# Routing tokens to experts in a two-layer mixture-of-experts kernel: rows gathered by token index, and tiles made of two expert halves

## What was changed

Rows are no longer scattered by expert. The fronts are stored by token in a DRAM buffer `xd` with plain DMAs. A routed slot is split into a half-tile index (72 of them) and a row in it (128). VectorE builds one-hot rows of the half-tile index, scaled by the token's number, GpSimd one-hot rows of the row; 64 products of the two on TensorE, summed in PSUM, give a table with the token of each slot. From it GpSimd gathers, for each tile, two halves of 128 rows into SBUF, up to four tiles ahead, and SyncE transposes from SBUF. Slots without a token read one zero row. Expert regions are padded to 128 rows, so 72 halves make 36 tiles, and the two halves of a tile each have their own weights: the first product is 48 matmuls of 128 columns in place of 24 of 256, the GELU 8 activations of 128 columns in place of 4 of 256, the bias add 2 operations in place of 1; the second product keeps 24 matmuls of 256 columns. Besides: the scaling of the layer norm in the fronts moves from VectorE to ScalarE; the first layer loads and splits most weights later; the split weights are written to DRAM in 18 pieces between the routed tiles; in the second layer the last router product stands behind the first shared tiles.

```diff
 TR = 256
 NB = 4
 BT = NB * NT
-NTILE = NM * TOK * 2 // TR + E - 1
-CAPR = NM * TOK + TR
-XROWS = E * CAPR + TR
+TU = 128
+NTILE = (NM * TOK * 2 // TU + E) // 2
+CAPR = NM * TOK
+NTHR = NM * TOK // TU
+NHALF = 2 * NTILE
+NCOL = NM * NT
+NOROW = NM * TOK // 2
+FLOOR = 12582912.0
 
 SX = 64.0
 SW = 64.0
...
-                                 zero[:, :, :]).then_inc(zp.sem, 16)
+                row = M * 4 * 128 + (1 if M >= NM // 2 else 0)
+                sp.dma_start(xd[row:row + 512, :].rearrange("(j p) w -> p j w", p=128),
+                             xhl(f).rearrange("p j l d -> p j (l d)")).then_inc(xd_st[f % 2].sem, 16)
 
             def load_tile(r):
-                n, i = divmod(r, NTILE)
-                if i == 0:
-                    for M in range(NM):
-                        sp.wait_ge(sc[M].sem, sc[M].at(n))
-                    sp.wait_ge(zp.sem, zp.at(n))
-                    if n == 0:
-                        sp.wait_ge(zdum.sem, zdum.at(0))
...
-                        sp.wait_ge(mm1_ps.sem, mm1_ps.at(shared_at(1, 1, 1)))
-                if i >= 4:
+                sp.wait_ge(xr_ld[r % 4].sem, xr_ld[r % 4].at(r // 4))
+                if r >= 4:
                     sp.wait_ge(mm1_ps.sem, mm1_ps.at(routed_at(r - 4)))
-                row = sp.value_load(tab[0:1, 2, i:i + 1], min_val=0, max_val=XROWS - TR)
-                sp.dma_start_transpose(xT(r).rearrange("p l c t -> p (l c) t"), xg[bass.ds(row, TR), :])\
-                  .then_inc(xt_ld[r % 4].sem, 16)
+                sp.dma_start_transpose(xT(r).rearrange("p h l c t -> p (h l c) t"),
+                                       xr(r).rearrange("p h w -> p (h w)")).then_inc(xt_ld[r % 4].sem, 16)
 
             def store_tile(r):
...
                 sp.dma_start(yg[i * TR:(i + 1) * TR, :].rearrange("(t p) d -> p t d", p=128), ybuf(r))\
                   .then_inc(y_st[r % 2].sem, 16)
 
+            def spill_expert(e):
+                at = slice(e * WE // 2, (e + 1) * WE // 2)
+                sp.dma_start(sp_hi[:, at], ov_hi[:, at]).then_inc(spill.sem, 16)
+                sp.dma_start(sp_lo[:, at], ov_lo[:, at]).then_inc(spill.sem, 16)
+
             def routed(n):
                 for i in range(NTILE + 3):
                     r = n * NTILE + i
+                    if n == 0 and i == 3:
+                        sp.wait_ge(w_lo.sem, w_lo.at(NU))
+                        sp.dma_start(b2[:, :], consts_in[:, C_B2:C_BLK]).then_inc(c_b2.sem, 16)
+                        sp.dma_start(csc[:, :], consts_in[:, C_BLK:C_END]).then_inc(c_sc.sem, 16)
+                    if n == 0 and i >= 6 and i % 3 == 0 and i // 3 - 2 < NU:
+                        spill_expert(i // 3 - 2)
                     if i < NTILE:
                         load_tile(r)
                     if i >= 3:
@@ -434,19 +447,17 @@
             for M in range(1, NM):
                 load_x(M)
             sp.wait_ge(dve_c.sem, dve_c.at(0, 4))
-            sp.dma_start(xg[E * CAPR:XROWS, :].rearrange("(p t) c -> p t c", t=2), zero[:, :, :])\
-              .then_inc(zdum.sem, 16)
+            sp.dma_start(xd[NOROW:NOROW + 1, :], zero[0:1, :]).then_inc(zdum.sem, 16)
             for M in range(NM):
-                front_transpose(0, M)
-                load_weights(M + 1)
-            load_weights(NU)
-            sp.wait_ge(w_lo.sem, w_lo.at(NU))
-            sp.dma_start(b2[:, :], consts_in[:, C_B2:C_BLK]).then_inc(c_b2.sem, 16)
-            pads(0)
-            sp.wait_ge(sc[6].sem, sc[6].at(0))
-            sp.dma_start(csc[:, :], consts_in[:, C_BLK:C_END]).then_inc(c_sc.sem, 16)
-            sp.dma_start(sp_hi, ov_hi[:, :]).then_inc(spill.sem, 16)
-            sp.dma_start(sp_lo, ov_lo[:, :]).then_inc(spill.sem, 16)
+                front_out(0, M)
+                if M == 0:
+                    load_weights(1)
+                elif M == 3:
+                    load_weights(2)
+                elif M >= 5:
+                    load_weights(M - 2)
+            for k in range(6, NU + 1):
+                load_weights(k)
             routed(0)
 
...
@@ -525,14 +536,30 @@
                 pool.wait_ge(ln_ve.sem, ln_ve.at(f))
                 pool.tensor_tensor(f_rs[f % 2], f_ve[f % 2], neg_half, ALU.pow).then_inc(ln_rs.sem, 1)
 
-            def scatter(n, M):
-                f = n * NM + M
-                pool.wait_ge(rt.sem, rt.at(2 * n + M // NB))
-                for j in range(NT):
-                    for k in range(2):
-                        pool.indirect_dma_start(xg, bass.IndirectOffsetOnAxis(ap=idx[:, M * NT + j, k:k + 1], axis=0),
-                                                xhl(f)[:, j, :, :].rearrange("p l d -> p (l d)"), None)\
-                            .then_inc(sc[f % NM].sem, 16)
+            def row_one_hots(n, b):
+                pool.wait_ge(rt.sem, rt.at(2 * n + b))
+                if n == 0 and b == 0:
+                    pool.wait_ge(c_in.sem, c_in.at(0))
+                for k in range(2):
+                    for i in range(BT):
+                        last = pool.tensor_scalar(row_of[b][:, k * BT + i, :], io, brow[:, k, b * BT + i:b * BT + i + 1],
+                                                  None, ALU.is_equal)
+                last.then_inc(b_ok.sem, 1)
+
+            def gather_tiles(n):
+                pool.wait_ge(tok_ok.sem, tok_ok.at(n))
+                for i in range(2):
+                    pool.wait_ge(xd_st[i].sem, xd_st[i].at((n + 1) * NM // 2 - 1))
+                if n == 0:
+                    pool.wait_ge(zdum.sem, zdum.at(0))
+                for i in range(NTILE):
+                    r = n * NTILE + i
+                    if r >= 4:
+                        pool.wait_ge(xt_ld[r % 4].sem, xt_ld[r % 4].at(r // 4 - 1))
+                    for h in range(2):
+                        pool.indirect_dma_start(xr(r)[:, h, :], None, xd,
+                                                bass.IndirectOffsetOnAxis(ap=token[:, 2 * i + h:2 * i + h + 1], axis=0))\
+                            .then_inc(xr_ld[r % 4].sem, 16)
 
             def gather(n, M):
...
+            for M in range(NM):
                 front_rstd(M)
-            scatter(0, 0)
-            front_rstd(NM - 1)
-            for M in range(1, NM):
-                scatter(0, M)
+            for b in range(2):
+                row_one_hots(0, b)
+            gather_tiles(0)
             all_stored(0)
             gather(0, 0)
...
@@ -652,26 +677,37 @@
                                      start=False, stop=j == BT - 1)
                 last.then_inc(pos_ps.sem, 1)
 
+            def tokens(n):
+                for b in range(2):
+                    pe.wait_ge(b_ok.sem, b_ok.at(n, b + 1))
+                    for i in range(2 * BT):
+                        if i % BT == 0:
+                            pe.wait_ge(a_ok.sem, a_ok.at(n, 2 * b + i // BT + 1))
+                        last = pe.matmul(ps_tok, row_of[b][:, i, :], half_of[b][:, i, :],
+                                         start=b == 0 and i == 0, stop=b == 1 and i == 2 * BT - 1)
+                last.then_inc(tok_ps.sem, 1)
+
...
+                    base = [pe.value_load(tab[0:1, 0, 2 * t.a + h:2 * t.a + h + 1], min_val=0, max_val=E * WE)
+                            for h in range(2)]
                     pe.wait_ge(xt_ld[r % 4].sem, xt_ld[r % 4].at(r // 4))
                     a = xT(r)
 
-                    def moving(l, c):
-                        return a[:, l, c, :]
+                    def moving(l, c, h):
+                        return a[:, h, l, c, :]
                 else:
                     f = t.phase * NM + t.a
-                    base = E * WE
+                    base = [E * WE]
...
-                            pe.matmul(dst, we_hi[:, w], moving(0, c), start=c == 0, stop=False)
-                            pe.matmul(dst, we_hi[:, w], moving(1, c), start=False, stop=False)
-                            last = pe.matmul(dst, we_lo[:, w], moving(0, c), start=False, stop=c == DC - 1)
+                        for h in range(len(base)):
+                            n = TR // len(base)
+                            at = (k % 2) * TR + h * n
+                            dst = P[(u % 2) * 2 + g][:, at:at + n]
+                            for c in range(DC):
+                                w = bass.ds(base[h] + (c * I + k * 128), 128)
+                                pe.matmul(dst, we_hi[:, w], moving(0, c, h), start=c == 0, stop=False)
+                                pe.matmul(dst, we_hi[:, w], moving(1, c, h), start=False, stop=False)
+                                last = pe.matmul(dst, we_lo[:, w], moving(0, c, h), start=False, stop=c == DC - 1)
...
@@ -942,16 +982,18 @@
                 if M >= 2:
                     router(1, M - 2)
                 y_apply(M)
-                if M == NB + 2:
-                    positions(2)
             router(1, NM - 2)
             pe.wait_ge(pq_ok.sem, pq_ok.at(NM - 1))
-            router(1, NM - 1)
             for M in range(BEFORE[1]):
```

(211 more changed lines are left out.)

176 lines of the change are left out of this document (84 added, 92 removed).

## The computation

```python
x = x + 0.5 * ffn(layernorm(x))
x = x + attn(layernorm(x))
x = x + 0.5 * ffn(layernorm(x))

def ffn(hidden):                            # D = 256, H = 512, E = 8 experts, TOP_K = 2
    flat = hidden.reshape(T, d)
    router_probs = softmax(flat @ router_w + router_b)
    topk_probs, topk_idx = top_k(router_probs, 2)
    weights = zeros.at[arange(T)[:, None], topk_idx].add(topk_probs)
    sh = gelu(flat @ sw1 + sb1)
    shared_out = sh @ sw2 + sb2
    h1 = gelu(einsum('td,edh->teh', flat, rw1) + rb1[None])
    expert_out = einsum('teh,ehd->ted', h1, rw2) + rb2[None]
    return shared_out + einsum('ted,te->td', expert_out, weights)
```

## Baseline

| what | value |
|---|---|
| time, median of 3 runs | 1434.15 us (1432.15 to 1435.31) |
| the profiled execution's own time | 1435.69 us |
| its span in the profile | 1433.9 us |
| busy share: PE, PEld, DVE, ACT, POOL | 79%, 59%, 52%, 45%, 24% |
| chain that ended last: PE, POOL, DVE, DMA | 63%, 15%, 7%, 4% |
| POOL `xg` (line 533) in that chain | 9% |
| POOL `dyn` (line 545) in that chain | 3% |

### Profiler output for the unedited kernel

The page is one execution under the profiler, slowest core; times in us unless marked ns, Lnnn a source line. Parts: engine busy times, 40 slices in busy tenths (PEclk is TensorE's granted clock), DMA queues, the critical chain, the costliest instruction groups (busy, mean ns, idle before and its releaser), DMA issues.

```text
span 1433.9 us, 23552 instructions
## 1 busy us (share of the span) xinstructions
PE 1126.4 (79%) x7708; PEld 849.5 (59%) x7708; DVE 740.5 (52%) x1708; ACT 639.4 (45%) x1411; POOL 342.9 (24%) x400
## 2 busy tenths in 40 slices
PE   3871008999996799999999999897557699999850
PEld 3651007888885455555655655465446588888750
DVE  5675302433434477788788765256463233334452
ACT  4554004555553356566556555333133355555420
POOL 1008730000004033133123100011367100000475
PEclk9986558999998799999999999999779799999985
DMA  7336583444443012011111100433275344444244
GB/s 252 89 88 191 193 333 75 105 104 104 99 88 100 15 48 57 25 49 45 30 45 45 30 15 1 132 67 66 59 279 213 82 104 104 100 101 94 92 145 134
DMA packets 193201, 143.32 MB, mean 100 GB/s; under 512 B 155456, under 2 KB 175680, under 8 KB 192064
## 3 DMA queue, kind: packets, MB, share of 16 engines
q1 hardware_dynamic: 180512, 107.90, 27.8%
q0 software_dynamic: 12288, 33.57, 7.2%
q10 hardware_dynamic: 288, 0.36, 0.1%
HBM read 45.06 MB, written 59.51 MB: 73 GB/s over the span
## 4 chain that ended last, share of the span: by engine, by line
PE 63%; POOL 15%; DVE 7%; issue 6%; ACT 4%; DMA 4%; POOLq 0%; SPq 0%; DVEq 0%; ACTq 0%
PE ps L630 16%; POOL xg L533 9%; PE ps L712 6%; PE ps L713 6%; PE ps L714 6%; PE ps L693 5%; PE ps L694 5%; PE ps L695 5%; PE ps L831 4%; PE ps L864 4%; PE ps L890 4%; POOL dyn L545 3%; DMA xg<-dyn,idx 2%; ACT dyn L969 1%; DVE stats L1270 1%
## 5 line engine op out<-in xcount | busy, mean ns | idle before, releaser
L1241 DVE SCALAR_TENSOR_TENSOR dyn<-dyn 128x512 f16<-128x512 f32 (+1 forms) x240 | 176.2, 737 | 380.8 <-ACT dyn L969 380.7
L693 PE MATMUL ps<-dyn,ov_hi 128*128 128x256 f16 x880 | 243.4, 277 | 94.2 <-DMA dyn<-xg 94.2
L1003 ACT ACTIVATE dyn<-ps,cst 128x256 f32<-128x256 f32 x440 | 182.7, 466 | 266.6 <-PE ps L695 235.4
L712 PE MATMUL ps<-ov_hi,dyn 128*128 (+1 forms) x880 | 245.3, 279 | 39.2 <-DVE dyn L1241 39.2
L545 POOL DMA_INDIRECT dyn<-yg,gidx x128 | 130.1, 1017 | 504.1 <-DMA yg<-dyn 463.0
L713 PE MATMUL ps<-ov_hi,dyn 128*128 (+1 forms) x880 | 245.3, 279 | 0.0
L714 PE MATMUL ps<-ov_lo,dyn 128*128 (+1 forms) x880 | 245.3, 279 | 0.0
L694 PE MATMUL ps<-dyn,ov_hi 128*128 128x256 f16 x880 | 243.4, 277 | 0.0
L695 PE MATMUL ps<-dyn,ov_lo 128*128 128x256 f16 x880 | 243.2, 276 | 0.0
L969 ACT ACTIVATE dyn<-dyn 128x512 f16<-128x512 f32 (+1 forms) x240 | 159.5, 665 | 104.0 <-DVE dyn L1276 87.6
L693 PEld LDWEIGHTS ps<-dyn,ov_hi 128*128 (+1 forms) x880 | 87.3, 99 | 105.6 <-issue 94.5
(11 more groups left out here) (204 smaller groups left out, 1676.6 us busy)
## 6 DMA issues: line engine op xcount, KB each, us to landing
yg<-dyn SPq DMA_DIRECT2D x78, 256.0 KB, 2.1
b<-w_experts SPq DMA_DIRECT2D x18, 512.0 KB, 4.7
spill_hi<-ov_hi SPq DMA_DIRECT2D x1, 4608.0 KB, 17.3
spill_lo<-ov_lo SPq DMA_DIRECT2D x1, 4608.0 KB, 28.6
xg<-zero SPq DMA_DIRECT2D x17, 256.0 KB, 5.0
x<-x_in SPq DMA_DIRECT2D x8, 512.0 KB, 8.8
qd<-b SPq DMA_DIRECT2D x8, 512.0 KB, 2.7
ov_hi<-spill_hi SPq DMA_DIRECT2D x1, 4096.0 KB, 22.3
```

Of the source, the lines that this page charges most:

```text
L693: pe.matmul(dst, we_hi[:, w], moving(0, c), start=c == 0, stop=False)
L712: pe.matmul(dst, hh(u)[:, k, tok], we_hi[:, w], start=k == 0, stop=False)
L1003: act.activation(gel[:, k, :], P[(u % 2) * 2 + g][:, (k % 2) * TR:(k % 2 + 1) * TR], ACT.Gelu, scale=1.0 / (SX * SW), bias=cst[:, bass.ds( ...
L1241: return dve.scalar_tensor_tensor(dst, src, scale, hi, ALU.mult, ALU.subtract)
```

## On the chip

New time over old: 1.0441, so slower.

The changed kernel takes 1497.77 us (median of 4, 1494.81 to 1500.56) against 1434.73 us: a ratio of 1.0441, interval 1.0414 to 1.0468. It is slower by 63 us, where 105 us faster had been forecast.

What follows compares the result with a forecast made beforehand. The prediction took TensorE to bound the routed stages, with the scatter ahead of them leaving it idle. First layer, second layer and fewer tiles gave 1434 - 52 - 33 - 20 = 1329 us, range 1290 to 1400.

Steps and rivals of the forecast that it cites:

- the price of the halved first product: Routed tiles, first product: matmuls of 128 columns were taken to cost half of those of 256 columns.
- weight loads should hide: Halved first product: sixteen 16-column matmuls, each with its own weights, take 0.55 us, so loading weights should add nothing.
- The rival that was named: Routed tiles: register-addressed 128-column matmuls issue no faster than 256-column ones; tile 7.9 us, kernel near 1509 us; slower 0.08.
- Three tiles fewer: Routed stages of both layers: 3 x 5.3 x 2 = 32 us saved if 128 columns cost half of 256.
- twice the activations: Routed tiles: more activations lengthen the way from first to second product; 12 us taken off the gain of 32.
- the net 20: Routed stages: gain from fewer tiles, 32 us, with 12 taken off for the activations: minus 20 us.
- The earlier start in the first layer: Ahead of the first layer's routed tiles: scatters leave the path, first tile near 168 us instead of 220, minus 52.
- the condition that the late weight splits end in time: First layer: the late weight splits must end before the first routed tile; no size of its own.
- The one-hots: Routing ahead of the routed tiles: estimated 15 us, with VectorE and GpSimd side by side.
- The second layer: Ahead of its routed tiles: shared tiles start earlier and cover most of the chain; 18.6, 11.7 and some 3, minus 33.
- the wait of 18.6 us for the first tile: Second layer, TensorE ahead of the routed tiles: this wait was to go, minus 18.6 us.
- the norm's wait of 11.7 us: Second layer, norm behind scatters in GpSimd's queue: this wait was to go, minus 11.7 us.

## Looking back

### Why the prediction was wrong

The forecast was 1329 us (1290 to 1400), made of minus 52 us for an earlier start of the routed tiles in the first layer, minus 33 in the second, and minus 20 for three tiles fewer per layer. Measured were 1497.77 us. The main cause is TensorE's instruction stream: two register bases per tile double the weight addresses that it computes (12 to 24) and the registers it loads (1 to 2), and together with matmuls of half the length this takes 7.55 us per tile where the array needs 5.3. With the halved matmuls put into the kernel before, a second base alone took it from 1438.39 to 1538.7 us. With the tiles left whole and the new routing kept, the kernel took 1364.39 us; the halves thus cost 133 us, 2 x (36 x 7.55 - 39 x 5.24) = 135.

- **The step that failed** is the price of the halved first product: the forecast said that weight loads should hide and, on that, that 128 columns cost half of 256, and so put the instructions between the matmuls at nothing. The part on weight loads was right: with the kernel before cut into matmuls of 128 columns and a shared address, they ran 55 ns apart with a weight load each, and the kernel took 1438.39 us, 0.3% more than before. The conclusion was wrong because the row it rested on, sixteen router matmuls in 0.55 us, shows matmuls at constant addresses, and those of the routed tiles have computed ones. Before the change half as many such computations were there and cost nothing visible: a group of three matmuls of 256 columns keeps the array busy for 0.33 us, and the stream needs 0.235 us for most groups of three with their two register operations, 0.25 on average, as the changed kernel's timeline shows. Halving the columns brings the array's time to 0.165 us, below the stream's.
- **The rival that was named** came closest: register-addressed matmuls of 128 columns no faster than those of 256, a tile of 7.9 us, 1509 us. The tile took 7.55 and the kernel 1498. Its form was not right (within a group they do run at 55 to 60 ns), its chance of 0.08 was far too low. Nothing in the rows spoke against it: they held no halved matmul with a computed address. That the only evidence for the gain came from a form without the disputed part should have given the rival a third or more.
- **The halves' second cost**, about 0.9 us ahead of each tile, was not in the forecast. It needs the eight addresses of the second product: with constant addresses there, and both register loads kept, it closed to 0.11 us in most tiles and the kernel took 1431.47 us.
- **Three tiles fewer** were forecast as 32 us, less 12 for twice the activations. Once the stream is out of the way, with one load and 12 addresses per tile (both halves then use one expert's weights), 36 tiles ran at 5.30 us in the second layer, 191 us where 39 whole ones took 204.6, and nothing had to be taken off, since ScalarE and VectorE kept up. In the first layer eight longer tiles left 200 us where whole ones took 206. Together that is 18.6 us, 1345.79 against 1364.39. That this is near the net 20 is luck in part: the loss sits in one layer, at every third tile, and its cause stays open.
- **The earlier start in the first layer**, forecast 52 us, was 42.9 (first routed matmul at 177.24 us in place of 220.09). What failed here is the condition that the late weight splits end in time. The one-hots, estimated at 15 us, took VectorE 18 and ended at 156.7; TensorE's wait of 6.9 us for GpSimd's ended before that, at 155.84, so GpSimd's cost next to nothing. The first gather was issued at 159.45. But VectorE's remaining splits came behind the one-hots and ended at 173.2 us, and only then, at 173.60, were the first transposes issued, behind the last weight loads in SyncE's queue, which had waited for those splits. This is also the way of the chain that ended last. In the second layer, with no splits, the first transposes came 4.5 us behind the first gather (1109.89 and 1114.37 us). By that the splits cost some 10 us here, an estimate that wasn't tried. The lines, of the timeline of all engines:

```profile
138.36 9.36 DVE L1475 TENSOR_SCALAR csc<-cst,arow 128x72 f16<-128x72 f32 x32
147.63 9.11 DVE L1475 TENSOR_SCALAR dyn<-cst,arow 128x72 f16<-128x72 f32 x32
155.84 2.10 PE L686 MATMUL ps<-dyn 128*128 128x72 f16 x32 [6.93 <-POOL dyn L545]
159.45 1.22 POOL L560 DMA_INDIRECT dyn<-xd,token  x1 [3.66 <-DVE token L1481]
171.97 1.23 DVE L1299 SCALAR_TENSOR_TENSOR ov_lo<-b,ov_hi 128x1024 f16<-128x1024 f32 x1 [1.53 <-ACT ov_hi L1011]
173.60 4.00 SPq L417 DMA_TRANSPOSE dyn<-dyn  x3
```

- **The second layer**, forecast 33 us, gave 23.2: the wait of 18.6 us for the first tile went, a new one of 6.8 for GpSimd's one-hots came, and the norm's wait of 11.7 us fell only to 7.7. Here GpSimd's 64 one-hots stand on the chain that ended last; GpSimd's timeline:

```profile
1065.72 41.45 POOL L545 TENSOR_SCALAR dyn<-cst,brow 128x128 f16<-128x128 f32 x64 [15.90 <-DVE brow L1445]
```

One took about 0.65 us, and the forecast had no row of its own for them: the products, waiting for the last, ran at 1107 us, and the shared tiles did not cover that.

- **Behind the second layer's routed tiles** 4 us were gained that the forecast doesn't name, with whole tiles too (104.76 us before, 100.64 and 100.48 after). With them the routing gave 70 us where 85 had been forecast.
Where two changes come together, time the one alone that touches no inner loop: with the routing alone the kernel was 4.9% faster, and the halves on top of it made the whole 4.4% slower than before.

### What the hardware showed that was not expected

- Matmuls of 128 columns in fp16, each with its own load of 128 x 128 weights, ran 55 to 56 ns apart through whole first products of 48, at a granted clock of 1.00, half the distance of 256 columns (109 ns).
- A stream that is the limit costs nothing at the lower clock: at 1.2 GHz (granted 0.50) the first routed tile's matmuls started 0.10 to 0.11 us apart with their addresses computed, where a group of three thus takes 0.32 us of array time and the stream needs 0.25. After the rise to 2.4 GHz (granted 1.00) no pause showed through the rest of that tile and the first five groups of the next, to 185.13 us.
- GpSimd's comparison of 128 x 128 with a scalar per row came every 0.66 us (128 of them in 84.1 us), VectorE's of 128 x 72 with two scalars every 0.29 us (32 in 9.36 us).
